# Rotating the later keys and queries on VectorE out of the projection banks, with a new order of loads, in an attention layer with a gate

**Trace summary.** The page is one execution under the profiler, slowest core; times in us unless marked ns, Lnnn a source line. Parts: engine busy times, 40 slices in busy tenths (PEclk is TensorE's granted clock), DMA queues, the critical chain, the costliest instruction groups (busy, mean ns, idle before and its releaser), DMA issues.

```text
span 332.6 us, 13446 instructions; the slowest of 8 cores (329.6 to 332.6 us)
## 1 busy us (share of the span) xinstructions
PE 313.1 (94%) x5878; PEld 176.4 (53%) x5878; DVE 249.2 (75%) x451; ACT 198.2 (60%) x438; POOL 134.0 (40%) x205
## 2 busy tenths in 40 slices
PE   4799998998998989999999999999999999999994
PEld 3644644665675666554545655555555554534440
DVE  2746966866687767998999887879999999930135
ACT  1202312746566657565696575676878778798950
POOL 4310568464788898324302223213212121214243
PEclk9998999999999999999999999999999999999999
DMA  6971798535221353440310210201000000000003
GB/s 159 312 245 38 176 164 160 179 96 135 51 53 30 74 149 101 129 118 2 94 42 3 51 36 31 56 34 35 5 3 4 4 3 5 2 3 2 2 2 126
DMA packets 15471, 24.24 MB, mean 73 GB/s; under 512 B 3358, under 2 KB 9366, under 8 KB 15190
## 3 DMA queue, kind: packets, MB, share of 16 engines
q1 hardware_dynamic: 14166, 21.69, 25.3%
q10 hardware_dynamic: 1248, 1.70, 1.8%
HBM read 17.16 MB, written 6.03 MB: 70 GB/s over the span
## 4 chain that ended last, share of the span: by engine, by line
PE 67%; DVE 7%; DMA 6%; ACT 6%; POOL 5%; issue 5%; SPq 3%; DVEq 0%; POOLq 0%; ACTq 0%
PE pp L698 21%; PE st L698 16%; PE o_ps L865 15%; PE pp L797 5%; ACT probs L1133 4%; PE pp L703 3%; DVE mp L897 3%; DMA q_stack<-q_parts 3%; DMA x_t<-x 2%; PE pp L743 2%; PE pp L802 1%; DMA k_parts<-parts 1%; POOL probs L1218 1%; SPq L588 1%; PE pp L820 1%
## 5 line engine op out<-in xcount | busy, mean ns | idle before, releaser
L1133 ACT ACTIVATE probs<-st 128x512 f32<-128x512 f32 (+3 forms) x384 | 168.3, 496 | 74.8 <-PE st L698 72.7
L897 DVE TENSOR_REDUCE mp<-pp 128x1 f32<-128x512 f32 (+3 forms) x297 | 180.8, 652 | 33.0 <-PE pp L802 22.7
L698 PE MATMUL st<-q_stack,k_stack 99*32 99x512 bf16 (+3 forms) x1536 | 133.1, 327 | 2.7 <-ACT probs L1133 2.1
L1218 POOL TENSOR_SCALAR_AFFINE_SELECT probs<-probs 128x512 f32<-128x512 f32 x64 | 40.6, 635 | 101.4 <-ACT probs L1133 101.2
L698 PEld LDWEIGHTS st<-q_stack,k_stack 99*32 99x32 bf16 x1536 | 54.7, 96 | 44.1 <-ACT probs L1133 26.8
L865 PE MATMUL o_ps<-probs,v_ones 128*32 128x512 f32 (+3 forms) x704 | 74.5, 483 | 0.0
L797 PE MATMUL pp<-k_stack,q_stack 96*32 96x352 bf16 (+10 forms) x916 | 65.4, 274 | 1.2 <-DMA q_stack<-q_parts 1.0
L698 PE MATMUL pp<-k_stack,q_stack 96*32 96x512 bf16 x512 | 52.4, 381 | 0.4
L802 PE MATMUL pp<-k_stack,q_stack 128*32 128x128 bf16 (+1 forms) x976 | 50.1, 200 | 0.2 <-issue 0.2
L797 PEld LDWEIGHTS pp<-k_stack,q_stack 96*32 96x32 bf16 x916 | 32.9, 96 | 25.5 <-issue 11.0
L802 PEld LDWEIGHTS pp<-k_stack,q_stack 128*32 128x32 bf16 x976 | 32.4, 97 | 17.3 <-issue 13.0
(11 more groups left out here) (91 smaller groups left out, 282.1 us busy)
## 6 DMA issues: line engine op xcount, KB each, us to landing
q_stack<-q_parts SPq DMA_DIRECT2D x15, 192.0 KB, 3.5
q_parts<-parts SPq DMA_DIRECT2D x3, 768.0 KB, 4.5
out<-x_t SPq DMA_DIRECT2D x8, 256.0 KB, 2.1
q_stack<-q_parts SPq DMA_DIRECT2D x15, 128.0 KB, 3.4
x_t<-x SPq DMA_DIRECT2D x6, 256.0 KB, 8.8
w_qk<-wqk SPq DMA_DIRECT2D x5, 256.0 KB, 10.4
cos_sin<-rope_q SPq DMA_DIRECT2D x2, 512.0 KB, 8.3
w_f<-wf SPq DMA_DIRECT2D x1, 1024.0 KB, 12.3
```

The source lines that it names most:

```text
L698: mm = nc.tensor.matmul(to[j:j + 32, :], stationary[:, j:j + 32], moving, start=start, stop=stop)
L897: nc.vector.tensor_reduce(mp[:, n % 2, h:h + heads, column], got[:, 0:heads * width].rearrange("p (h k) -> p h k", h=heads), AX.X, ALU.max ...
L1133: nc.scalar.activation(probs[:, z % PBUF, h, 0:n], st[:, unit % ST_BANKS, 0:n], ACT.Exp).then_inc(exp_done, 1)
L1218: nc.gpsimd.affine_select(out=probs[:, z % PBUF, :, 0:P], in_=probs[:, z % PBUF, :, 0:P], pattern=[[0, R], [1, P]], compare_op=ALU.is_ge, ...
```

**Old kernel.**

| | before |
|---|---|
| time, median of 3 | 334.3 us (333.81 to 335.05) |
| the profiled execution's own time; its span | 334.3 us; 332.6 us |
| TensorE (PE) busy | 313.1 us, 94% |
| VectorE (DVE) busy | 249.2 us, 75% |
| ScalarE (ACT) busy | 198.2 us, 60% |
| GpSimd (POOL) busy | 134.0 us, 40% |
| granted TensorE clock, mean of the slowest core | 0.989 |

**Reference program.**

```python
# x: (8, 1024, 512); 32 query heads and 8 key/value heads of 16
xn = layernorm(x)
q, k, v = heads(xn @ wq), heads(xn @ wk), heads(xn @ wv)
def rope(x):                       # on q and on k
    even, odd = x[..., ::2], x[..., 1::2]
    return interleave(even * cos - odd * sin, even * sin + odd * cos)
scores = causal(rope(q) @ rope(k).T / 4)
s = (softmax(scores) @ v) @ wo
g = silu(xn @ (weight * scale[:, None]).T + bias)
out = x + s * g
```

**Patch.** Tiles 3, 4 and 5 are now rotated by VectorE straight from the PSUM banks, in six single operations (`TURN`), each set behind one row maximum of a slot; ScalarE's copies of those banks and GpSimd's rotations go, while `PART` and `SPLIT` stay where they were in kind. Tile 2 stays with GpSimd. SyncE asks for all tiles of x in order; before, ScalarE asked for the tiles 1 and 3. The loads behind the prologue are reordered: the queries of step 1 before the rest of the keys. Loads of the queries of step 6 and later are asked for at most six slots ahead of their first use. GpSimd's splitting of the maxima (`S`) comes first among its side work of a slot.

```diff
-TURNED_JOBS = [("E", 0, 0), ("O", 0, 0), ("K", 0)]
+TURNED_JOBS = [("E", 0, 0), ("O", 0, 0), ("K", 0), ("K", 1)] + [(e, 1, i) for e in "EO" for i in range(2)]
...
 for m in (3, 4, 5):
-    for job in TILE_JOBS[m]:
-        ACT_SIDE[JOB_END[job] + 1].append(("EVAC", job))
     r = JOB_END[TILE_JOBS[m][-1]] + 1
-    POOL_SIDE[r] += [("ROPE", m, 0)]
-    POOL_SIDE[r + 1] += [("ROPE", m, 1)]
-    POOL_SIDE[r + 2] += [("ROPE", m, 2)]
-    ACT_SIDE[r + 3] += [("PART", m, 0)]
-    POOL_SIDE[r + 3] += [("SPLIT", m, 0)]
-    ACT_SIDE[r + 4] += [("PART", m, 1)]
-    POOL_SIDE[r + 4] += [("SPLIT", m, 1)]
-    STORE_SLOT[m] = r + 6
-    SP_SIDE[r + 6].append(("STORE", m))
+    for odd, job in enumerate(TILE_JOBS[m]):
+        DVE_SIDE[JOB_END[job] + 1] += [("TURN", m, step) for step in (range(6) if m == 3 else range(2 * odd, 2 + 4 * odd))]
+    slots = (r + 1, r + 2, r + 3, r + 4)
+    for part in range(2):
+        ACT_SIDE[slots[2 * part]].append(("PART", m, part))
+        POOL_SIDE[slots[2 * part + 1]].append(("SPLIT", m, part))
+    STORE_SLOT[m] = slots[3] + 1
+    SP_SIDE[STORE_SLOT[m]].append(("STORE", m))
...
-    POOL_SIDE[A_END[s]].append(("S", s))
+    POOL_SIDE[A_END[s]].insert(0, ("S", s))
...
         z = max(FIRST[s - QBUF + 1], STORE_SLOT[4 + (s % KV) // 4] + 1 if s >= KV else 0)
+        z = max(z, A_START[s] - 6)
...
-        def rope_banks(eng, m, odd):
+        def rope_banks(eng, m, step):
...
+            if step == 0:
...
                 wait_made(eng, job)
                 times(ev[:, b, 0, cols], got, table[:, 0, :]).then_inc(roped[m], 1)
+            elif step == 1:
+                times(turn[:, 0, 0, cols], got, table[:, 1, :]).then_inc(dve_read if i else roped[m], 1)
+            elif step == 2:
+                wait_made(eng, job)
+                times(turn[:, 0, 1, cols], got, table[:, 0, :]).then_inc(roped[m], 1)
+            elif step == 3:
+                times(ev[:, b, 1, cols], got, table[:, 1, :]).then_inc(dve_read, 1)
+            elif step == 4:
+                eng.wait_ge(roped[m], roped_count(m) - 2)
+                wait_read(eng, ("O", hf, i - 1) if i else job)
+                nc.vector.tensor_tensor(ev[:, b, 0, cols], ev[:, b, 0, cols], ev[:, b, 1, cols],
+                                        ALU.subtract).then_inc(roped[m], 1)
+            else:
+                eng.wait_ge(roped[m], roped_count(m) - 1)
+                nc.vector.tensor_tensor(ev[:, b, 1, cols], turn[:, 0, 0, cols], turn[:, 0, 1, cols],
+                                        ALU.add).then_inc(roped[m], 1)
...
-            for t in range(0, HT, 2):
+            for t in range(HT):
                 load_x(sp, t)
...
-                          ("KFIRST", 0, (1,)), ("KFIRST", 0, (0,)), ("BIAS", 0), ("KEDGE", 1), ("QEDGE", 1), ("KLOAD", 0)]
-                         + [("QLOAD", s) for s in range(1, 4)]
-                         + [("MLOAD", 0), ("QEDGE", 2), ("QEDGE", 3), ("STORE", 2), ("TABLE", 1), ("QEDGE", 4),
-                            ("QLOAD", 4)]):
+                          ("KFIRST", 0, (1,)), ("KFIRST", 0, (0,)), ("BIAS", 0), ("QEDGE", 1), ("QLOAD", 1), ("KEDGE", 1),
+                          ("KLOAD", 0), ("QEDGE", 2), ("QLOAD", 2), ("MLOAD", 0), ("QEDGE", 3), ("QLOAD", 3),
+                          ("STORE", 2), ("TABLE", 1), ("QEDGE", 4), ("QLOAD", 4)]):
...
-                run(SLOTS[z], sorted(first + DVE_SIDE[z], key=lambda n: n[0] not in ("Y", "W", "WP")))
+                run(SLOTS[z], sorted(first + DVE_SIDE[z], key=lambda n: n[0] not in ("Y", "W", "WP", "TURN")))
...
-            for t in range(1, HT, 2):
-                load_x(act, t)
```

More of the change, by code:

```diff
@@ L274 @@
 IN_PARTS = (0, 1)
+TURNS = (1, 0, 3, 4, 5)
 for m in (3, 4, 5):
-    for job in TILE_JOBS[m]:
-        ACT_SIDE[JOB_END[job] + 1].append(("EVAC", job))
     r = JOB_END[TILE_JOBS[m][-1]] + 1
-    POOL_SIDE[r] += [("ROPE", m, 0)]
-    POOL_SIDE[r + 1] += [("ROPE", m, 1)]
-    POOL_SIDE[r + 2] += [("ROPE", m, 2)]
-    ACT_SIDE[r + 3] += [("PART", m, 0)]
-    POOL_SIDE[r + 3] += [("SPLIT", m, 0)]
-    ACT_SIDE[r + 4] += [("PART", m, 1)]
-    POOL_SIDE[r + 4] += [("SPLIT", m, 1)]
-    STORE_SLOT[m] = r + 6
-    SP_SIDE[r + 6].append(("STORE", m))
+    for odd, job in enumerate(TILE_JOBS[m]):
[6 more added lines that the diff above has]
+    SP_SIDE[STORE_SLOT[m]].append(("STORE", m))
 ACT_SIDE[0] += [op for op in ACT_T if op[1] >= HT] + [("TANH", HT - 1)]
@@ L513, in rope_step @@
                                     ALU.add).then_inc(roped[m], 1)
-        def rope_banks(eng, m, odd):
-            cols, b = tile_columns(m), m % 2
-            table, job = (cos_sin, ("EO"[odd], 0, 0)) if m else (cos_sin_k, ("K", 0))
-            got = pp[:, BANK_OF[job], slice(0, HALF) if m else slice(odd * KCOLS, (odd + 1) * KCOLS)]
-            times = functools.partial(nc.vector.tensor_tensor, op=ALU.mult)
[L522 to L526, removed]
+        def rope_banks(eng, m, step):
+            cols, b, hf, i = tile_columns(m), m % 2, m // 3, m % 3
+            table, odd = (cos_sin if i else cos_sin_k), step // 2 % 2
+            job = ("EO"[odd], hf, i - 1) if i else ("K", hf)
+            got = pp[:, BANK_OF[job], slice(0, HALF) if i else slice(odd * KCOLS, (odd + 1) * KCOLS)]
+            times = functools.partial(nc.vector.tensor_tensor, op=ALU.mult)
+            if step == 0:
+                eng.wait_ge(table_loaded[0 if i else 1], 16 * (hf + 1))
+                if m != TURNS[0]:
+                    last = TURNS[TURNS.index(m) - 1]
+                    eng.wait_ge(roped[last], roped_count(last))
+                if hf:
+                    eng.wait_ge(split[m - 2], 2)
@@ L550, in roped_count @@
         def roped_count(m):
-            return 4 if m == 1 else 5
+            return 4 if m in (1, 4, 5) else 5
         def stored_count(m):
@@ L618, in transfer @@
             elif kind == "KEDGE":
-                heads = slice(0, 1) if n == 0 else slice(1, 2 * KV)
+                heads = slice(0, FIRST_HEADS) if n == 0 else slice(FIRST_HEADS, 2 * KV)
                 count = heads.stop - heads.start
@@ L777, in small @@
                                 pe.wait_ge(k_loaded[i], 48)
-                        pe.wait_ge(k_edge_loaded[0 if n == 0 else 1], 16)
+                        pe.wait_ge(k_edge_loaded[0 if n < FIRST_HEADS else 1], 16)
                         pe.wait_ge(q_loaded[n % QBUF], 48 * (n // QBUF + 1))
@@ L940, in side @@
                     nc.vector.tensor_tensor(w_f[:, n, :], w_f[:, n, :], scale_bc[:, :], ALU.mult).then_inc(wf_scaled, 1)
+                elif kind == "TURN":
+                    rope_banks(dve, n, name[2])
                 elif kind == "SPLIT":
@@ L1015, in _ @@
             run([("T", 2)], [("LN", HT), ("LN", HT + 1)])
-            rope_banks(dve, 1, 0)
+            for step in range(2):
+                rope_banks(dve, 1, step)
             for t in range(HT + 2, NT):
                 side(("LN", t))
-            rope_banks(dve, 1, 1)
-            for odd in range(2):
-                rope_banks(dve, 0, odd)
+            for step in range(2, 6):
+                rope_banks(dve, 1, step)
+            for step in range(6):
+                rope_banks(dve, 0, step)
             for name in ([("SPLIT", 1, 0), ("SPLIT", 0, 0), ("SPLIT", 0, 1), ("SPLIT", 1, 1)]
@@ L1106, in copy_sums @@
                 nc.scalar.copy(o_sb[:, s % 2, cols], sums_of(g)[:, cols]).then_inc(o_copied, 1)
-            for t in range(1, HT, 2):
-                load_x(act, t)
             for name in [("T", 0), ("T", 1), ("T", 3), ("PART", 1, 0), ("STORE", 1, 0), ("PART", 0, 0), ("PART", 0, 1),
                          ("PART", 1, 1), ("STORE", 1, 1), ("QLOAD", 0, (0,)), ("EVAC", ("E", 0, 1)), ("STORE", 1, 2),
-                         ("EVAC", ("O", 0, 1)), ("QLOAD", 0, (1,)), ("EVAC", ("V", 0)), ("QLOAD", 0, (2,)), ("TANH", 0),
+                         ("EVAC", ("O", 0, 1)), ("QLOAD", 0, (1, 2)), ("EVAC", ("V", 0)), ("TANH", 0),
                          ("PART", 2, 0), ("TANH", 1), ("PART", 2, 1), ("TANH", 2)]:
```

**Effect.** New time over old: 0.9897, so faster.

| | before | changed |
|---|---|---|
| time, executions compared | 334.46 us median (333.81 to 335.05, 4) | 329.86, 330.48, 331.36, 332.35 us |
| ratio, 95% interval | | 0.9897 (0.9853 to 0.9941) |
| span of the profiled execution, slowest core | 332.6 us (core 5) | 327.7 us (core 0) |
| spans of all cores | 329.6 to 332.6 us | 324.1 to 327.7 us |

The ratio times 334.46 us is 331.0 us, 3.4 us less.

A forecast was written before the change was run, and what follows sets the result against it. TensorE, busy 94% of the span, was taken as the bound, so only idle time could be won: 334.3 - 1.3 - 0.8 - 1.8 + 1.2 = 331.6 us, range 328.8 to 334.8.

The forecast's parts named there:

- Start: Kernel start: all x on one queue lands third and fourth tiles some 2 us earlier, closing the statistics gap; 1.3 us off.
- End of the prologue: TensorE's single 1.0 us wait for queries of step 1 goes, as they are asked for before key loads; 0.8 us off.
- Slots: Slots at 80 to 120 us: without rotations on GpSimd and five copies on ScalarE, TensorE's waits shrink; 1.8 us back.
- Cost: Rotation steps add some 10.8 us to VectorE; row maxima come late and hold their banks, costing TensorE 1.2 us.
- forecast net of the slots: Slots at 80 to 120 us: 1.8 us back less 1.2 us for late row maxima, 0.6 us.
- The way to the other side: Rotation steps delay row maxima in five slots beyond the banks' buffer; TensorE stalls some 5 us, about 335.4 us; slower 0.12.

The follow-up runs named there:

- experiments 1 to 6: Against before, in order: x by SyncE 0.9979; new loads 0.9946; rotations, old loads 0.9957; tile 4 part copies late 333.56 us; its store earlier 333.66 us; both 1.0006.

**Why the prediction was right, and where its steps were off.**

The time fell by 3.4 us (ratio 0.9897, interval 0.9853 to 0.9941), to 331.0 us; 331.6 was forecast. **The main cause is two halves of about the same size that add.** With the new loads alone the kernel took 0.9946 of its time (0.9913 to 0.9979), 1.8 us less, as tiles of x come earlier on most cores and TensorE's wait for the queries of step 1 is gone; with the rotations on VectorE and the old loads 0.9957 (0.9924 to 0.9991), 1.4 us less. In the second half the largest single piece is a stall of ScalarE in slot 12, which no longer comes: the slot went from 5.88 to 4.32 us. Next is slot 18, from 5.14 to 3.92 us in the mean of all cores.

*Start: 1.3 us were put on asking for all x at the head of one queue.* The size was too large, and the direction is likely but not clear of noise: with that alone the ratio was 0.9979 (0.9944 to 1.0015), about 0.7 us. The third tile was taken at 9.45 us in the row used, but that was the core on which x came latest; the median of the 8 cores was 7.7 us, and 6.9 us after the change. A row of the slowest core had been taken for all.

*End of the prologue: 0.8 us for the queries of step 1.* The runs agree. From x alone to x with the new list the ratio fell by 0.0033, 1.1 us (their intervals overlap), and TensorE's wait of 1.0 us (2.0 us with x alone) is gone.

*Slots: 1.8 us back from relieving GpSimd and ScalarE.* The size nearly held: slots 12 to 21 shrank from 34.8 to 32.6 us. The route was only half seen. The prediction pointed at rotations between GpSimd's masks and its splitting of the maxima; what stopped TensorE was ScalarE. It stood 1.81 us at the bf16 copy of tile 4, which waited for GpSimd's last rotation step, with three score tiles behind it in its queue. With that copy and its companions one slot later and nothing else changed, slot 12 fell from 5.88 to 3.35 us. But the meeting came back at tile 5: ScalarE waited 2.1 us, and TensorE as long behind it.

Whether the work had to leave GpSimd is not shown. With the copies of tile 4 late and its store earlier, the time was that of before (ratio 1.0006, 0.9983 to 1.0030), but on half of the cores TensorE's clock fell to half for 3.4 us behind the wait at tile 5. Without such a fall slots 12 to 21 took 33.7 us, with it 35.3 to 35.4. With the copies of both tiles late and the store left in place they took 33.7 us in the median of four cores: three of them waited 1.6 to 2.4 us for the later queries from DRAM, and the fourth, which did not, took 31.9 us. So order alone, with every rotation still on GpSimd, gives half of the gain on most cores and all of it on one. With the rotations on VectorE, in the two traces that have them, no core shows ScalarE's wait for a rotation, TensorE's for later queries, or a fall of the clock in these slots. That fits an earlier end of the rotation: a two-input operation on 128x512 fp32 takes 1.27 us on GpSimd and 0.69 us on VectorE in the trace of before, and from the bank no copy by ScalarE (0.58 us) is needed first. It fits as well that the changed list has the copies and the store earlier. The Trainium skill calls VectorE about twice as fast for such work ("GPSIMD Engine Reference", Key points); these two rows agree.

*Cost: 1.2 us for late row maxima.* TensorE's new waits are 3.0 us (2.0 for maxima, 1.0 for a rotation step). In slots 1 to 11, where little is won against them, they lengthen the kernel by about 0.9 us. VectorE is busy 36.4 of 40 us between 80 and 120 us, where 38 had been worked out. The forecast net of the slots was 0.6 us, and 1.4 us was measured (interval 0.3 to 2.5 us); gain and cost can't be told apart more finely, since both fall in slots 12 to 21.

*The way to the other side*, five stalled slots and 335.4 us, did not come: two of them, slots 5 and 9, are 0.5 and 0.8 us longer, and slot 14 too by 0.8 us, but that one follows a slot that was short only because slot 12 had been long.

What stays open: TensorE's pause of 0.7 to 1.8 us in slot 18 of before, on seven of eight cores, gone after the change. Asking for the 768 KB store of tile 4 some 6.6 us earlier shortened slot 18 by 0.47 us in the mean, not by the 1.2 us of the change. With the copies of tile 4 late the pause was gone on seven cores, and with that and the earlier store on all eight, with the rotations still on GpSimd; so it hangs on the order too. The later query loads and the place of the splitting, which came with the rotations, were not isolated.

**What to carry to other kernels.**

An in-order engine that copies what a slower engine makes stops everything behind the copy: look for such a wait in the list of the fast engine, not at the slow engine's busy share. Moving the copy can move the wait to the next meeting, and then to the store and load behind it; follow the whole chain to its last user, or make the producer earlier. Before a null result is read as "no effect", compare the granted clock core by core: here a wait of 2 us was followed on half of the cores by a fall that cost 1.6 us more. And take a start-up time from all cores and more than one execution before it goes into a sum: here one core's row was 1.8 us off the median of 8, and one execution's clock was worth 1.7 us.

**What the runs showed of the hardware.**

The granted clock of 0.81 came and went without any change in the kernel. In the profile of before all eight cores had it for two stretches of 7 to 15 us each; the profiles of the changed kernel and of experiments 1 to 6 don't show it, and in the one with both tiles' copies late four cores had it from about 20 to about 182 us. The Trainium skill describes such a level, 13/16 of the full clock ("TensorE: Matmul & The Clock Gate", Part 1, on the peak-current limiter). 13/16 is 0.8125 and the rows show 0.81; that it holds while the load lasts is not what this case shows, as the clock of before went back to 1.00 at 45 to 64 us with TensorE busy on.

The granted clock also fell to 0.50 of full, 1.2 of 2.4 GHz, in the middle of the slots. With the copies of tile 4 late and its store earlier, TensorE waited 2.0 to 2.1 us in slot 18 on all eight cores, and behind that wait the clock fell for 3.4 us on four of them. The length of the wait alone doesn't decide it: it was 2.13 us on a core where the clock stayed and 1.98 us on one where it fell. Slots 18 to 21 took 16.4 us with the fall and 14.8 without: 1.6 us.

TensorE's pause in the value projection of slot 18, made of many short matmuls, ended 1.3 to 1.5 us after the end of a 16 KB instruction load on seven of eight cores of before, while its own length ran from 0.7 to 1.8 us; the eighth core has no pause. With x alone, with all new loads and with the earlier store it ended 1.3 to 1.6 us after such a load, on all eight cores of each. In the changed kernel the load ended 1.9 to 2.4 us before the slot's first exponential, and no pause came. It is a coincidence in traces; what delays the load was not isolated by a run.
